# Row maximum of eight slots in one VectorE reduction, in a graph attention kernel

**Profile.** The page is one execution under the profiler, slowest core; times in us unless marked ns, Lnnn a source line. Parts: engine busy times, 40 slices in busy tenths (PEclk is TensorE's granted clock), DMA queues, the critical chain, the costliest instruction groups (busy, mean ns, idle before and its releaser), DMA issues. The chain is left out here.

```text
span 3074.4 us, 40926 instructions
## 1 busy us (share of the span) xinstructions
PE 2488.5 (81%) x9350; PEld 1222.3 (40%) x9350; DVE 2541.3 (83%) x3836; ACT 2038.1 (66%) x5902; POOL 1842.4 (60%) x1791
## 2 busy tenths in 40 slices
PE   0268888888888888888888857999999369999990
PEld 0133333333333333344444346444444234444440
DVE  7279999999999999999988873888888438888882
ACT  0168887888888888888777532666666036666651
POOL 8777776776777777731110041777775257777733
PEclk9579999999999999999988955999999669999995
DMA  2133333333333333322112133444433023333320
GB/s 76 47 83 93 95 95 93 98 96 92 96 94 92 95 95 91 100 89 63 63 56 62 47 103 68 102 105 105 99 97 90 17 77 89 96 88 94 90 65 19
DMA packets 178134, 254.86 MB, mean 83 GB/s; under 512 B 54613, under 2 KB 125989, under 8 KB 177806
## 3 DMA queue, kind: packets, MB, share of 16 engines
q1 hardware_dynamic: 107076, 194.54, 19.3%
q0 software_dynamic: 70976, 59.42, 10.5%
HBM read 170.33 MB, written 83.26 MB: 82 GB/s over the span
## 5 line engine op out<-in xcount | busy, mean ns | idle before, releaser
L669 POOL DMA_INDIRECT record<-in_x,edge_in x758 | 776.0, 1024 | 231.1 <-issue 230.8
L1570 POOL DMA_INDIRECT got<-projected,message_at x720 | 696.4, 967 | 319.9 <-issue 218.0
L819 PE MATMUL bank<-pair,same_node 128*128 128x512 f32 x1722 | 836.0, 603 | 0.0
L725 ACT ACTIVATE pair<-bank,runs 128x32 f32<-128x32 f32 x3936 | 728.6, 339 | 112.0 <-PE bank L831 112.0
L1603 PE MATMUL bank<-hot,x_parts 128*128 128x512 bf16 x2808 | 660.1, 380 | 40.7 <-ACT hot L1637 40.6
L897 DVE TENSOR_TENSOR pair<-bank,runs 128x512 f32<-128x512 f32 x738 | 462.0, 679 | 46.9 <-PE bank L839 46.9
L819 PEld LDWEIGHTS bank<-pair,same_node 128*128 128x128 f32 x1722 | 340.6, 198 | 345.8 <-issue 333.3
L1603 PEld LDWEIGHTS bank<-hot,x_parts 128*128 128x128 bf16 x2808 | 276.5, 102 | 391.3 <-issue 133.9
L682 POOL DMA_INDIRECT runs<-records,facts x123 | 169.1, 1375 | 403.0 <-DVE pair L897 303.7
L1633 ACT ACTIVATE distance<-layer_facts,minus_line 128x1024 bf16<-128x1024 f16 x312 | 341.0, 1140 | 37.4 <-DMA layer_facts<-fact_table 34.0
L1703 DVE SCALAR_TENSOR_TENSOR typed<-layer_facts,group_no,bank 128x512 f32<-128x512 uint8 x312 | 233.1, 747 | 135.7 <-PE bank L1611 128.3
(11 more groups left out here) (329 smaller groups left out, 3046.4 us busy)
## 6 DMA issues: line engine op xcount, KB each, us to landing
layer_facts<-fact_table SPq DMA_DIRECT2D x156, 512.0 KB, 3.6
row_sums<-stored SPq DMA_DIRECT2D x123, 256.0 KB, 2.1
records<-record SPq DMA_DIRECT2D x33, 816.0 KB, 4.5
row_facts_at<-row_table SPq DMA_DIRECT2D x123, 128.0 KB, 3.0
row_peaks<-run_rows SPq DMA_DIRECT2D x123, 128.0 KB
record<-in_x,edge_in POOLq DMA_INDIRECT x806, 2.4
got<-projected,message_at POOLq DMA_INDIRECT x720, 2.5
edge_in<-in_edges SPq DMA_DIRECT2D x33, 216.0 KB, 4.4
```

What stands on the lines that cost most here:

```text
L669: pool.indirect_dma_start(m.record[t][:, c, X_AT:X_AT + FEATS], None, d.x, bass.IndirectOffsetOnAxis(m.edge_in[t][:, c, FEATS:FEATS + 1], ...
L725: last = a.activation(pair[u1][:, s, :, f * FEATS:(f + 1) * FEATS], made[:, :, (f - low) * FEATS:(f - low + 1) * FEATS], ACT.Copy, scale=s ...
L819: last = t.matmul(sums_ps[:, :], same_first[v][:, :] if s == 0 else same[v][:, :], pair[v][:, s, :, :].rearrange("p c n -> p (c n)"), star ...
L1570: pool.indirect_dma_start(got[i][:, s, :], None, m.projected[k], bass.IndirectOffsetOnAxis(m.message_at[:, n, s:s + 1], 0)).then_inc(got_i ...
```

**Old kernel.**

| | before |
|---|---|
| median of 3 runs | 3075.73 us (3065.47 to 3082.6) |
| the profiled execution | 3076.28 us |
| its span | 3074.4 us |
| busy over the span: PE, DVE, ACT, POOL | 2488.5, 2541.3, 2038.1, 1842.4 us |
| busy in 800 to 1000 us: PE, DVE, ACT, POOL | 170.71, 190.74, 168.84, 146.97 of 200 us |
| PE clock granted in 800 to 1000 us | 0.97 |
| busy in 1400 to 1600 us: PE, DVE, ACT, POOL | 176.46, 184.82, 156.75, 23.73 of 200 us |

**Computes.**

```python
w_m = (efeat @ W_msg + b_msg).reshape(E, in_f, -1)      # E = 103125 edges, 16 x 16 channels
w_a = (efeat @ W_attn + b_attn).reshape(E, in_f, -1)
h_src = feat[src][:, :, None]
e1 = w_m * h_src
e2 = w_a * h_src
seg_max = jax.ops.segment_max(e2, dst, num_segments=N)  # N = 3125 nodes
ex = jnp.exp(e2 - seg_max[dst])
denom = jax.ops.segment_sum(ex, dst, num_segments=N)
attn = ex / denom[dst]
ft = jax.ops.segment_sum(e1 * attn, dst, num_segments=N)
return ft.sum(axis=1)
```

**Modification.** The three `tensor_tensor` maxima with the intermediate tile `higher` become one `tensor_reduce` whose input is the logits of the eight slots with the slot as the innermost axis. The instruction that builds the node matrix `same` moves from behind the copy into `runs` to the place between the products and the row maximum. The two multiplications by the messages are written as calls of a helper, in the same place and order.

```diff
-                        at_least(dve, row_peaked, n)
-                        v.tensor_tensor(higher[:, 0:4, :], pair[u][:, 0:4, 0, :], pair[u][:, 4:8, 0, :], ALU.max).then_inc(halved, 1)
-                        dve.wait_ge(halved, 2 * n + 1)
-                        v.tensor_tensor(higher[:, 4:6, :], higher[:, 0:2, :], higher[:, 2:4, :], ALU.max).then_inc(halved, 1)
-                        dve.wait_ge(halved, 2 * n + 2)
-                        v.tensor_tensor(row_peak[u][:, :], higher[:, 4, :], higher[:, 5, :], ALU.max).then_inc(row_peaked, 1)
+                        v.tensor_reduce(row_peak[u][:, :], pair[u][:, :, 0, :].rearrange("p s c -> p c s"), X, ALU.max).then_inc(row_peaked, 1)
```

```diff
+                    if is_block(n):
+
+                        dve.wait_ge(facts_in[u], 16 * q + 16)
+                        at_least(dve, summed, n - 2)
+                        v.tensor_tensor(same[u][:, :], row_facts[u][:, 1, :], m.own_end[:, bass.ds(n, 1)].broadcast_to([128, 128]), ALU.is_equal).then_inc(nodes_marked, 1)
                     if is_block(n):
 
                         dve.wait_ge(vec_made, NV * (n + 1))
                         dve.wait_ge(act_made, NA * (n + 1))
                         at_least(dve, peak_turned, n - 2)
...
                     if is_block(n2):
...
-                    if is_block(n):
-
-                        dve.wait_ge(facts_in[u], 16 * q + 16)
-                        at_least(dve, summed, n - 2)
-                        v.tensor_tensor(same[u][:, :], row_facts[u][:, 1, :], m.own_end[:, bass.ds(n, 1)].broadcast_to([128, 128]), ALU.is_equal).then_inc(nodes_marked, 1)
```

More of the change, by code:

```diff
@@ L545, in attention @@
         row_peak = ring("row_peak", [128, CHANNELS])
-        higher = ctx.enter_context(nc.sbuf_tensor("higher", [128, 6, CHANNELS], F32))
         row_facts = ring("row_facts_at", [128, 2, 128])
@@ L571, in attention @@
         vec_made, act_made, row_peaked, peak_turned = sem("vec_made"), sem("act_made"), sem("row_peaked"), sem("peak_turned")
-        halved, sums_begun = sem("halved"), sem("sums_begun")
+        sums_begun = sem("sums_begun")
         facts_in, peak_run, run_turned = sems("row_facts_in"), sem("peak_run"), sem("run_turned")
@@ L890, in step, with weigh @@
                     n = q * RING + u
+                    def weigh(h):
+                        if not is_block(o1):
+                            return
+                        half = slice(h * (SLOTS // 2), (h + 1) * (SLOTS // 2))
+                        dve.wait_ge(raised, 2 * o1 + h + 1)
+                        v.tensor_tensor(pair[v1][:, half, 1, :], pair[v1][:, half, 1, :], pair[v1][:, half, 0, :], ALU.mult).then_inc(weighed, 1)
                     if is_block(n):
@@ L940, in step @@
                                                  before[:, h, 128:129], ALU.add, ALU.max).then_inc(peak_run, 1)
[L941 to L945, removed]
+                    weigh(0)
+                    weigh(1)
                     if is_block(n):
```

**Outcome.** Slower: a run takes 11.0% more time than it did.

| | before | after |
|---|---|---|
| median of 8 runs each | 3073.77 us | 3410.98 us |
| range | 3065.34 to 3082.64 us | 3409.63 to 3412.07 us |
| ratio | | 1.1097, 95% interval 1.1078 to 1.1116 |
| profiled span | 3074.4 us | 3407.9 us |
| clock over the whole span | 0.909 | 0.842 |

The kernel became 337 us slower, 2.74 us for each of the 123 blocks. All of it is in the attention: the row maxima begin 149.5 to 2076.7 us into the span, 15.80 us apart, where the trees began 150.5 to 1744.7 us in, 13.07 us apart. The second part of the network is as it was: TensorE is busy for 1107.44 us of the 1,310 us from 1750 us on before, and for 1105.01 us of the 1,310 us from 2085 us on after, both at a clock of 0.88.

A forecast was written before the change was run, and what follows sets the result against it. VectorE was taken to bound the attention: 3.37 - 2.33 - 0.2 = +0.84 us a block, plus 0.03 for the scans, times 123 blocks gave +107 us, about 3,183 us. The range was 3,125 to 3,235 us.

The forecast's parts named there:

- The limiting engine: In the attention stage VectorE works almost without a gap, so what it gains or loses goes into all 123 blocks.
- The reduction: On VectorE in each block: one reduction read with jumps, 3.45 us (3.37 to next start), replaces the tree's 2.33 us.
- The wait filled by the node matrix: On VectorE ahead of the first maximum: the node matrix, moved up, fills the wait, 0.2 us saved a block.
- The wait of the scans for the transposes: Between row maximum transposes and scans only the copy remains: some 0.1 us wait in a third of blocks, +0.03 us.
- The way to the other side: If the 362 ns are extra fixed cost, the reduction takes 2.27 us, kernel near 3,040 us; chance of faster 0.17.

**Why the prediction was wrong.**

**The limiting engine: right for the kernel before, wrong for the one after.** VectorE set the pace before (190.74 of 200 us busy), and the prediction took that as given: what VectorE gets more costs its own length, in every block, and its waits for TensorE's products were put to grow by nothing. This is the step that failed. After the change VectorE waits 1.79 us a block for the products where it waited 0.30 us, and 0.18 us for the subtraction's input where it waited 0.01 us. This is 1.66 us of the 2.73 us that a block became longer, and it comes from a lower TensorE clock (below), the main cause of the outcome.

**The reduction: slower than the tree, as forecast, and its size a little low.** The prediction took 1.61 ns an element from the only reduction with jumps in the profile (64 bytes apart, 362 ns for 128 elements) and had 3.45 us. It measured 3.66 us, (3,663 - 156) / 2,048 = 1.71 ns an element, 2 KiB apart. The missing 0.21 us is 26 us over 123 blocks. With the maxima taken over eight adjacent elements and all else kept, the reduction took 2.29 us, so it is the jump that costs. The Trainium skill, "Vector Engine (DVE) Microarchitecture Reference", section "Measured stream behaviour on trn2", has 1.73 ns a column where one of two sources hops 4 KiB at every element, and 1.054 where all is contiguous; this case's 1.71 for a reduction with its single source is close to it.

**The wait filled by the node matrix: right, and too small.** Forecast were 0.2 us a block, 25 us. The node matrix moved up alone, with the tree kept, gave 3025.97 us against 3072.03, 46 us: the wait was filled, and in the stretch 1400 to 1600 us the clock rose from 0.92 to 1.00. In the profiled executions 23 us had been gained by the 101st block and 51 us by the last, so the larger part came behind it, with the clock.

**The wait of the scans for the transposes: not there.** Some 0.1 us in a third of the blocks was forecast; in the changed kernel, over 400 to 1600 us, the scans had 0.5 us of idle time ahead of them in all.

**The way to the other side, a jump that costs a fixed time and not one for each element: did not hold.** It needed a reduction of 2.27 us, and this one took 3.66 us.

**What was left out: TensorE's clock.** This is the main cause of the measured outcome. The prediction looked at TensorE only for the order of its transposes. Before, TensorE did not stand still ahead of the row maximum's transposes (0.0 us over 400 to 1600 us), and its clock was 0.97 in 800 to 1000 us. With the longer row maximum it stands still there for 0.98 us a block, on top of its other waits. The clock fell to 0.82 over the attention, and in one block of the trace TensorE did 6.07 us of gapless work at a mean of 0.58, mostly on its lower level, 1.2 and not 2.4 GHz. Two runs show this apart from the reduction. With the tree kept, the node matrix moved up and the first maximum done twice, 1.14 us of added work without a jump from element to element, the kernel took 3407.9 us at a clock of 0.81 (800 to 1000 us), as slow as the changed one. With the changed kernel as it is and ten idle matmuls (their result is never read) in TensorE's wait for the row maximum it took 3158.47 us at a clock of 1.00, and VectorE's wait for the products was 0.0 us (400 to 1200 us). The Trainium skill, "TensorE: Matmul & The Clock Gate", section "What's actually happening", describes the clock as throttled by default and released by activity; these two runs agree with it.

The 337 us split by the runs. The reduction itself is +151 us (3158.47 us for the changed kernel with idle matmuls, 3007.08 us for the tree with the matrix moved and eight idle matmuls a block). The node matrix moved up is -46 us. The clock is what idle matmuls give back in the changed kernel beyond what they give in the tree with the matrix moved: (3410.98 - 3158.47) - (3025.97 - 3007.08) = 252.5 - 18.9 = +234 us. That the three add up to 339 us follows from how they are formed and checks nothing; the medians come from more than one chip.

The terms that the prediction had named (reduction +128 us, node matrix -25 us, scans +4 us) made its +107 us; the runs give 151 - 46 = 105 us for them. That these agree is luck: the reduction was put 23 us too low and the node matrix 21 us too small, and the two misses cancel.

**What to carry to other kernels.**

Before a delay is put on one engine, look at what another engine does while it waits for it: here a further TensorE gap of 0.98 us a block came with a clock of 0.82 in place of 0.97, in the block looked at, most of the work behind the gaps ran at the lower level, and 140 us of added VectorE work cost 382 us (3407.9 against 3025.97 us). A reduction over the outer axis saves instructions, but reads with a jump at every element, and this took 3.66 us where adjacent elements took 2.29 us: eight slots in three maxima over 256 adjacent channels (2.33 us from start to start) beat one reduction with jumps (3.58 us), although the tree reads and writes more. When two things change at once, time them apart: moving the node matrix was worth 46 us and was hidden behind the other half.

**What the runs showed of the hardware.**

- VectorE's reduction over float32 in SBUF: 2,286 ns for 2,048 elements where the eight of a maximum stand side by side, 3,663 ns where any two are 2 KiB apart.
- Adding work to TensorE can make a kernel faster: eight idle matmuls a block took the kernel with the matrix moved from 3025.97 to 3007.08 us, ten took the changed one from 3410.98 to 3158.47 us, each at a granted clock of 1.00 over 400 to 1200 us.
- The clock does not follow from the length of the waits alone. TensorE's longest single wait was 1.4 us in the changed kernel and 1.6 us in the kernel before (400 to 1200 us), at clocks of 0.82 and 0.97. And in the kernel whose reduction reads adjacent elements (2,286 ns), TensorE waited no longer than before: 0.0 us ahead of the row maximum's transposes in both, 1.11 us a block for the scans where it was 1.28 us. Yet its clock was 0.92 in place of 0.97, with some blocks at 12.3 us and some at 13.6, and it took 3069.94 us. Why it loses its clock more often was not tried and stays open; that the loss came with the clock is shown by the 2998.26 us of the same kernel with eight idle matmuls a block, at a clock of 1.00.
